# The order of the groups of products in a residual block: conv 1's outer group of each half put ahead of conv 2's inner group

### What is the reference?

```python
identity = x                                   # (32, 64, 56, 56)
out = relu(bn(conv3x3(x, w1), g1, b1, m1, v1)) # the kernel calls it hidden
out = bn(conv3x3(out, w2), g2, b2, m2, v2)
return relu(out + identity)
```

### Which lines change?

TensorE runs, for each half of a step, conv 1's outer products of image s and then conv 2's inner ones of image s-1; before, it was the other way round. VectorE and ScalarE run the same operations on the same tiles in another order: the low and high parts of `x_outer` move from the end of a step to the following one, `hidden`'s second half is written in the same step as its first, and the three splits of `hidden` follow one another. In steps 0 and 1 the weights of conv 2 are prepared in other places, and in step N (the last image) TensorE does both outer groups of image N-2 before the inner ones of image N-1. The waits follow: one of them, of `sum_hidden`, is dropped from image 2 on, and one is added in the last image.

```diff
--- before.py
+++ after.py
@@ -409,7 +409,8 @@
                 rows = hidden_rows(half)
 
                 dve.wait_ge(hidden_ready, 2 * n + (2 if half is None else half + 1))
-                wait(dve, inner[2], 4 * n)
+                if not isinstance(n, int) or n < 2:
+                    wait(dve, inner[2], 4 * n)
                 nc.vector.tensor_tensor(t_inner[:, 0, rows], hid_data[:, 0, rows, 0:WQ], hid_data[:, 1, rows, 0:WQ],
                                         ALU.add).then_inc(th_ready["t1"], 1)
 
@@ -426,6 +427,8 @@
 
                 if is_step(n, 0):
                     dve.wait_ge(hidden_ready, 2)
+                if is_step(n, N - 1):
+                    dve.wait_ge(hidden_ready, 2 * n + half + 1)
                 wait(dve, hlo_ready["outer"], n)
                 nc.vector.tensor_tensor(t_outer[:, :, rows], hid_cols[:, :, rows, 0:WQ],
                                         hid_cols[:, :, rows, 1:WQ + 1], ALU.subtract).then_inc(th_ready["outer"], 1)
@@ -445,76 +448,68 @@
                     sum_hidden(N - 1, 0)
                     difference_hidden(N - 1, 0)
                     outer_hidden(N - 1, 0)
+                    join(2, N - 2, 1, before_conv2(N - 2))
+                    outer_hidden(N - 1, 1)
+                    sum_hidden(N - 1, 1)
+                    difference_hidden(N - 1, 1)
                     split_hidden("t1", N - 1, kl % 2, 0)
                     split_hidden("t2", N - 1, kl % 2, 0)
-                    sum_hidden(N - 1, 1)
-                    difference_hidden(N - 1, 1)
-                    join(2, N - 2, 1, before_conv2(N - 2))
                     split_hidden("outer", N - 1, kl % 2, 0)
-                    outer_hidden(N - 1, 1)
                     split_hidden("t1", N - 1, kl % 2, 1)
                     split_hidden("t2", N - 1, kl % 2, 1)
+                    split_hidden("outer", N - 1, kl % 2, 1)
                     join(2, N - 1, 0, before_conv2(N - 1))
-                    split_hidden("outer", N - 1, kl % 2, 1)
                     return
 
                 if is_step(s, 0):
 
                     join(1, 0, 0, (2, -2))
+                    low_weights(dve, 1)
                     difference_x(1, 1)
                     join(1, 0, 1, (2, -2))
-                    low_weights(dve, 1)
+                    outer_x(1, 1)
                     split_x("inner", 1, 1)
-                    outer_x(1, 1)
                     scale_filters_2()
-                    return
-                if is_step(s, 1):
-
-                    outer_hidden(0)
-                    join(1, 1, 0, (2, -1))
                     dve.wait_ge(w2_scaled, 1)
                     double_inner_filters(dve, 2, chain(dve, prep[2]))
-                    join(1, 1, 1, (2, -1))
+                    return
+                if is_step(s, 1):
+
                     sum_hidden(0)
+                    join(1, 1, 0, (2, -1))
+                    outer_hidden(0)
                     difference_hidden(0)
                     difference_x(2, 2)
+                    low_weights(dve, 2)
+                    join(1, 1, 1, (2, -1))
                     split_hidden("outer", 0, 0)
-                    outer_x(2, 2)
                     split_x("inner", 2, 2)
                     join(2, 0, 0, before_conv2(0))
-                    low_weights(dve, 2)
-                    split_x("outer", 2, 2)
-                    return
+                    outer_x(2, 2)
+                    return
+                if ahead:
+                    difference_x(s + 1, ka)
                 if last:
                     sum_hidden(s - 1)
+                    difference_hidden(s - 1)
                 if there_is(s, s - 2):
                     join(2, s - 2, 1, before_conv2(s - 2))
                 if last:
-                    difference_hidden(s - 1)
+                    outer_hidden(s - 1)
+                if now:
+                    split_x("outer", s, k)
+                    join(1, s, 0, (2, s - 2))
                 if last:
                     split_hidden("t1", s - 1, kl % 2)
-                if now:
-                    join(1, s, 0, (2, s - 2))
-                if last:
                     split_hidden("t2", s - 1, kl % 2)
-                if last:
-                    outer_hidden(s - 1)
-                if ahead:
-                    difference_x(s + 1, ka)
+                    split_hidden("outer", s - 1, kl % 2)
                 if now:
                     join(1, s, 1, (2, s - 2))
-
                 if ahead:
                     outer_x(s + 1, ka)
-                if last:
-                    split_hidden("outer", s - 1, kl % 2)
-                if ahead:
                     split_x("inner", s + 1, ka)
-
                 if last:
                     join(2, s - 1, 0, before_conv2(s - 1))
-                if ahead:
-                    split_x("outer", s + 1, ka)
 
             run(dve, step)
 
@@ -621,14 +616,13 @@
                     residual(N - 1, kl, 0)
                     high_hidden("t1", N - 1, kl % 2, 0)
                     high_hidden("t2", N - 1, kl % 2, 0)
-                    relu_hidden(N - 1, 1)
                     high_hidden("outer", N - 1, kl % 2, 0)
-                    relu_out(N - 2, 0)
-                    copy_sum(2, N - 1, 0)
                     high_hidden("t1", N - 1, kl % 2, 1)
                     high_hidden("t2", N - 1, kl % 2, 1)
                     residual(N - 1, kl, 1)
+                    relu_out(N - 2, 0)
                     high_hidden("outer", N - 1, kl % 2, 1)
+                    copy_sum(2, N - 1, 0)
                     relu_out(N - 2, 1)
                     copy_sum(2, N - 1, 1)
                     return
@@ -646,44 +640,44 @@
 
                     copy_sum(1, 1, 0)
                     copy_sum(1, 1, 1)
-                    high_hidden("outer", 0, 0)
-                    residual(0, 0, 0)
                     act.wait_ge(w2_scaled, 1)
                     double_outer_filters(2)
-                    residual(0, 0, 1)
+                    residual(0, 0, 0)
+                    high_weights(2)
+                    high_hidden("outer", 0, 0)
                     high_x("inner", 2, 2)
                     relu_hidden(1, 0)
-                    high_weights(2)
+                    residual(0, 0, 1)
                     copy_sum(2, 0, 0)
-                    high_x("outer", 2, 2)
+                    relu_hidden(1, 1)
                     copy_sum(2, 0, 1)
                     return
+                if now:
+                    high_x("outer", s, k)
                 if last:
-                    relu_hidden(s - 1, 1)
+                    high_hidden("t1", s - 1, kl % 2)
                 if now:
                     copy_sum(1, s, 0)
                 if last:
-                    high_hidden("t1", s - 1, kl % 2)
+                    high_hidden("t2", s - 1, kl % 2)
                 if there_is(s, s - 2):
                     relu_out(s - 2, 0)
                 if last:
-                    high_hidden("t2", s - 1, kl % 2)
-                if last:
+                    high_hidden("outer", s - 1, kl % 2)
                     residual(s - 1, kl, 0)
                 if now:
                     copy_sum(1, s, 1)
                 if there_is(s, s - 2):
                     relu_out(s - 2, 1)
-                if last:
-                    high_hidden("outer", s - 1, kl % 2)
-                    copy_sum(2, s - 1, 0)
-                    residual(s - 1, kl, 1)
                 if ahead:
                     high_x("inner", s + 1, ka)
                 if now:
                     relu_hidden(s, 0)
-                if ahead:
-                    high_x("outer", s + 1, ka)
+                if last:
+                    residual(s - 1, kl, 1)
+                    copy_sum(2, s - 1, 0)
+                if now:
+                    relu_hidden(s, 1)
                 if last:
                     copy_sum(2, s - 1, 1)
 
@@ -778,6 +772,7 @@
 
                     for half in range(2):
                         outer_products(2, N - 2, k % 2, half)
+                    for half in range(2):
                         inner_products_2(N - 1, half, half)
                     return
                 if is_step(s, 0):
@@ -805,8 +800,8 @@
                     pe.wait_ge(tx_ready["outer"], 2)
                     for half in range(2):
                         outer_products(1, 1, 1, half)
-                    pe.wait_ge(prep[2], 3)
-                    for half in range(2):
+                        if half == 0:
+                            pe.wait_ge(prep[2], 3)
                         inner_products_2(0, half)
                     pe.wait_ge(wlo_ready[2], 1)
                     return
@@ -822,12 +817,12 @@
                         pe.wait_ge(hlo_ready["outer"], s if is_step(s, N + 1) else s - 1)
                         outer_products(2, s - 2, k % 2, half)
                 for half in range(2):
+                    if now:
+
+                        pe.wait_ge(xlo_ready["outer"], s - 1)
```

(31 more changed lines are left out.)

### Where does the old version spend its time?

The page is one execution under the profiler, slowest core; times in us unless marked ns, Lnnn a source line. Parts: engine busy times, 40 slices in busy tenths (PEclk is TensorE's granted clock), DMA queues, the critical chain, the costliest instruction groups (busy, mean ns, idle before and its releaser), DMA issues.

```text
span 572.9 us, 8992 instructions
## 1 busy us (share of the span) xinstructions
PE 566.1 (99%) x3050; PEld 541.5 (95%) x3050; DVE 543.3 (95%) x465; ACT 493.2 (86%) x744; POOL 30.4 (5%) x41
## 2 busy tenths in 40 slices
PE   8999999999999999999999999999999999999997
PEld 4679999999999999999999999999999999999997
DVE  6999999999999999999999999999999999999985
ACT  4689888899888889888899888998888998888895
POOL 3000000000000000000000000000000000000000
PEclk9999999999999999999999999999999999999999
DMA  8735444545435554445554445554355554351013
GB/s 296 191 100 171 144 108 152 145 144 166 148 91 148 165 144 154 125 122 144 158 159 139 119 142 144 144 171 145 92 153 156 144 161 140 103 146 56 29 56 113
DMA packets 31407, 79.20 MB, mean 138 GB/s; under 512 B 2592, under 2 KB 19104, under 8 KB 31392
## 3 DMA queue, kind: packets, MB, share of 16 engines
q1 hardware_dynamic: 26784, 66.05, 31.7%
q0 software_dynamic: 4464, 12.89, 14.7%
q10 hardware_dynamic: 144, 0.07, 0.1%
HBM read 53.31 MB, written 25.69 MB: 138 GB/s over the span
## 4 chain that ended last, share of the span: by engine, by line
PE 95%; DMA 2%; DVE 1%; issue 1%; ACT 0%; SPq 0%; DVEq 0%
PE psum L708 95%; DMA x_inner<-x_dram 2%; DVE psum L404 0%; DVE x_outer L382 0%; DVE x_lo L390 0%; ACT x_hi L538 0%; DVE w_lo L198 0%; DVE out_sb L345 0%; ACT out_sb L608 0%; SPq L247 0%; SPq L269 0%; DVE t_outer L430 0%; DVEq L144 0%
## 5 line engine op out<-in xcount | busy, mean ns | idle before, releaser
L708 PE MATMUL psum<-x_hi,w_hi 128*128 128x420 f32 x488 | 168.8, 346 | 1.4 <-DVE w_lo L198 1.4
L708 PE MATMUL psum<-x_hi,w_lo 128*128 128x420 f32 x488 | 166.1, 340 | 0.0
L708 PE MATMUL psum<-x_lo,w_hi 128*128 128x420 f32 x488 | 165.8, 340 | 0.0
L404 DVE TENSOR_TENSOR psum<-psum,z 128x784 f32<-128x784 f32 (+1 forms) x128 | 126.8, 991 | 3.7 <-ACT hidden L578 1.6
L708 PEld LDWEIGHTS psum<-x_hi,w_hi 128*128 128x128 f32 x488 | 91.5, 188 | 7.5 <-issue 5.0
L708 PEld LDWEIGHTS psum<-x_lo,w_hi 128*128 128x128 f32 x488 | 91.7, 188 | 0.5
L708 PEld LDWEIGHTS psum<-x_hi,w_lo 128*128 128x128 f32 x488 | 91.7, 188 | 0.4
L708 PE MATMUL psum<-h_hi,w_hi 128*128 128x392 f32 x256 | 87.2, 341 | 0.0
L708 PE MATMUL psum<-h_lo,w_hi 128*128 128x392 f32 x256 | 87.2, 341 | 0.0
L708 PE MATMUL psum<-h_hi,w_lo 128*128 128x392 f32 x256 | 87.2, 340 | 0.0
L578 ACT ACTIVATE hidden<-psum,bias,half_inv 64x56 f32<-64x56 f32 (+2 forms) x128 | 84.6, 687 | 2.5 <-PE psum L708 1.2
(11 more groups left out here) (66 smaller groups left out, 805.7 us busy)
## 6 DMA issues: line engine op xcount, KB each, us to landing
x_sb<-x_dram SPq DMA_DIRECT2D x32, 814.0 KB, 4.8
out_dram<-out_sb SPq DMA_DIRECT2D x63, 392.0 KB, 2.8
x_inner<-x_dram SPq DMA_DIRECT2D x31, 406.0 KB, 3.2
x_inner<-x_dram POOLq DMA_DIRECT2D x31, 406.0 KB, 5.1
out_dram<-out_sb SPq DMA_DIRECT2D x2, 196.0 KB, 2.3
z<-w_dram SPq DMA_DIRECT2D x1, 384.0 KB, 3.6
out_sb<-w_dram SPq DMA_DIRECT2D x1, 384.0 KB, 6.3
bn<-params_dram ACTq DMA_DIRECT2D x1, 68.0 KB, 3.8
```

The costliest lines, as they stand in the source:

```text
L404: nc.vector.tensor_tensor(psum[:, half, EVEN:ODD + 1, 0:width], t1, z[:, half, :, 0:width], ALU.add).then_inc(joined[conv], 1)
L708: ins = nc.tensor.matmul(sums, w[:, i, far, :], t[:, j0:j1, 0:WQ], start=not onto and at == 0, stop=at == len(todo) - 1, skip_group_check= ...
```

### What were the times without the change?

| | |
|---|---|
| median of 3 runs | 574.03 us (573.83 to 574.92) |
| profiled execution | 574.53 us, span 572.9 us |
| TensorE (PE) busy | 566.1 us, 99% |
| VectorE (DVE) busy | 543.3 us, 95% |
| ScalarE (ACT) busy | 493.2 us, 86% |
| PE and DVE busy in the 120 us from 180 to 300 us | 120.0 and 116.8 us |
| GpSimd (POOL) busy | 30.4 us, 5% |
| granted TensorE clock | 1.0 of full speed |
| HBM | 79.20 MB moved, 138 GB/s over the span |

### Did it help?

The edit saved 1.4% of the run time.

The changed kernel takes 565.88 us (median of 6 runs, 565.70 to 566.15) where the kernel before takes 574.13 us: a ratio of 0.9855, 95% interval 0.9843 to 0.9868. That is 8.25 us less. The prediction was 569.0 us with a range from 566.0: the direction is right, the gain is larger than forecast and lies just outside the range.

What follows compares the result with a forecast made beforehand. The prediction took TensorE to bound the kernel, with VectorE close behind. It summed 574.0 - 5.0 (stalls) - 0.5 (start) + 0.5 (last image) = 569.0 us, range 566.0 to 573.8.

Steps and rivals of the forecast that it cites:

- TensorE is the bound and only small stalls can be won: Whole kernel: TensorE has 95% of the chain of waits, unbroken from 35.77 us; only small stalls inside the matmul stream winnable.
- Both stalls go, 5.0 us: First matmuls of the next step and of conv 2's second inner group: both stalls should go, minus 5 us together.
- VectorE's wait for hidden's second half sets its pace: VectorE, each step: its 0.43 us wait for hidden (13.0 us in 30) sets its pace and would stop doing so.
- TensorE's new order lets this happen: TensorE's step: conv 1's outer group ahead of conv 2's inner one lets ScalarE write hidden's second half 2.1 us earlier.
- The start: "0.5 us": Start: TensorE waits 1.4 us for w_lo; low weights come earlier, x_outer of image 2 later; only 0.5 us gain counted.
- The last image: "0.5 us of loss": Last image: no PE idle time to be won, so 0.5 us of loss was added.
- The way to a slower kernel (582 us, a new wait in the step): VectorE meets a new 0.7 us wait per step, becomes the bound; 30 steps add about 8 us: 582 us; slower 0.11.

### Why was the prediction right in direction and too small in size?

**The main cause of the measured time.** In a steady step TensorE needs 17.11 us for its 96 matmuls and took 17.36, because two of its groups started late: the first of a step (0.13 us lost), which waits for VectorE's last join, and the second inner group of conv 2 (0.11 us), which waits for ScalarE's second residual. The change removes both, 0.248 us x 28 steady steps = 6.9 us of the 8.5 us by which the trace got shorter; of the rest, 1.5 us is won in the first three steps and 0.1 us in the last image. The two losses don't simply add up: when only the residual was moved ahead of ScalarE's copies of conv 2's first-half sum in the kernel before, the step became 0.11 us longer, not shorter.

The first of these waits closes a loop (a chain of waits that leads from one step back to the same place of the next, so that its length is a floor for the step). TensorE's first outer group of conv 2 releases ScalarE's copy to out_sb; that copy lets VectorE join the first half of conv 1, 5.65 us into the step at the earliest; from there VectorE runs without a gap to its last join, and that releases TensorE's next step. In the kernel before that stretch is 11.58 us, and 5.65 + 11.58 + 0.15 us (296.20 to 296.35) = 17.38 us, the step:

```profile
283.69 0.83 ACT L613 ACTIVATE out_sb<-psum 128x784 f32<-128x784 f32 x1 [0.70 <-PE psum L708]
...
284.62 1.04 DVE L404 TENSOR_TENSOR psum<-psum,z 128x840 f32<-128x840 f32 x1
...
295.23 0.97 DVE L404 TENSOR_TENSOR psum<-psum,z 128x784 f32<-128x784 f32 x1
```

A second loop of the same length runs through hidden: ScalarE writes its second half behind TensorE's last group, VectorE's sum of hidden waits for that and starts 2.00 us into the step, and from there too VectorE has no gap up to its last join, which ends at 17.23.

In the kernel after the first stretch takes 9.84 us (280.61 to 290.45), because VectorE does the difference of x (0.89 us) and the column differences of hidden (1.76 us) ahead of the join and the low part of t1 (0.91 us) behind it; the last join ends 0.91 us before TensorE's next step begins at 291.36:

```profile
280.61 1.03 DVE L404 TENSOR_TENSOR psum<-psum,z 128x840 f32<-128x840 f32 x1
...
289.48 0.97 DVE L404 TENSOR_TENSOR psum<-psum,z 128x784 f32<-128x784 f32 x1
```

That this stretch sets the step was shown by moving one operation of 1.70 us (the low part of x_outer) from ahead of the join to behind it in the changed kernel: the stretch became 11.56 us, the step 17.33 us and the time 572.2 us instead of 565.9. The second wait shows in these rows, the second residual and the group that needs it, before and then after:

```profile
290.95 0.94 ACT L548 ACTIVATE psum<-x_inner 128x392 f32<-128x392 f32 x2
...
292.03 0.41 PE L708 MATMUL psum<-ti_hi,w_hi 128*128 128x392 f32 x1
```

```profile
286.57 0.92 ACT L543 ACTIVATE psum<-x_inner 128x392 f32<-128x392 f32 x2
...
289.24 0.34 PE L702 MATMUL psum<-ti_hi,w_hi 128*128 128x392 f32 x1
```

Before, the group begins 0.14 us after the residual ends (291.89); after, 1.75 us (287.49). That TensorE's order is what this wait needed is argued from the traces. What was not shown is a kernel with TensorE's old order and both stalls gone; whether there is one stays open.

**"TensorE is the bound and only small stalls can be won": right.** After the change TensorE's step is its matmuls back to back. The Trainium skill ("TensorE: Matmul & The Clock Gate", section "Wait — 56ns, not 53.3ns?") gives N / 2.4 GHz plus about 2.5 ns between the starts of two matmuls, 166 ns for 392 columns as an estimate. The trace doesn't agree: 178 ns at full clock, in both kernels, and 192 ns for 420 columns, for which the same formula gives 178 ns as an estimate. The measured spacing is the floor here.

**"Both stalls go, 5.0 us": right in kind, too small.** This is the term that was mis-sized. The prediction took for each stall only what the first matmul's record is longer (11 ns x 248 = 2.7 us) and doubled it. It left out the later start of that matmul itself, which no duration holds: 0.05 us at the start of a step and 0.036 us at the other place. From starts to starts the stalls are about 0.13 and 0.11 us, and the steady steps gave 6.9 us. In all the forecast was 5.0 us less and the traces show 8.5: 1.9 us of the difference lie in this term, 1.0 in the start and 0.6 in the last image.

**"VectorE's wait for hidden's second half sets its pace": half right.** With hidden's second half written earlier in the kernel before, that wait vanished and the step stayed at 17.37 us, since the loop through the copy to out_sb has the same length. In the changed kernel the early write is needed all the same: moved back behind the copies of conv 2's second-half sum, it made the kernel 585.3 us. The prediction named one loop where two of equal length had to be opened. It estimated the joins and the residuals over 1 us ahead of need after the change: the last join is 0.91 us ahead, the second residual 1.75.

**"TensorE's new order lets this happen": right, as one half of a pair.** TensorE's order alone took 602.9 us, since ScalarE then waited for the inner sum that had moved back and VectorE for ScalarE. VectorE's and ScalarE's orders alone took 756.6 us. What TensorE's order adds is a later deadline for the second residual. It is now asked for when the last group begins, 15.0 us into the step, and it is done at about 13.25. With TensorE's old order and only the difference of x moved on VectorE, the stall at the start of the step vanished and the one at that residual grew: 572.8 us, a gain of 1.2 us.

**The start: "0.5 us".** It was 1.5 us by the third step. TensorE's 1.4 us wait for the low weights of conv 2 went, and step 2 begins 1.97 us earlier; the later x_outer of image 2, for which the prediction took off 0.9 us, can have cost no more in step 2 than the 0.48 us by which that step is longer. No run took the start by itself, and its size is uncertain: three kernels of the experiments have the first steps of the kernel before, and in their traces step 2 begins at 34.97 to 35.27 us instead of 35.77; three have those of the kernel after, and there it begins at 33.59 to 33.89 us. So the earlier begin of step 2 is worth between 1.1 and 2.2 us.

**The last image: "0.5 us of loss".** The trace shows none: 30.27 against 30.38 us from the last full step's start to the end of the last matmul.

**The way to a slower kernel (582 us, a new wait in the step)** was real, though the whole change doesn't take it. With TensorE's order alone VectorE waited 0.7 us in each step (20.4 us in 29) for ScalarE's high part of the inner x, and the kernel took 602.9 us.

### What carries over to other kernels?

Where an engine is busy 100% of the time by its records, count its instructions in a fixed stretch and take stalls from starts to starts: a late start is in no duration. If the step is still longer than the engine's own work, write down each loop from its last wait back to itself with the measured times. When two loops have the same length, opening one wins nothing. Work that stands behind a late gate (here a join that can't start before 5.65 us into the step) is best moved ahead of it, into time that the engine spends anyway. Orders of several engines belong together: test the whole, and don't judge it by one engine's part.

### What was not expected of the hardware?

TensorE's granted clock fell after a short pause, and after the same pause in another kernel it did not. In the kernel with hidden's second half written earlier, TensorE stood still for 2.7 us in the last image, and then:

```profile
561.43 0.40 PE L708 MATMUL psum<-ti_hi,w_lo 128*128 128x392 f32 x1
561.63 0.53 PE L708 MATMUL psum<-ti_lo,w_hi 128*128 128x392 f32 x1
561.96 0.53 PE L708 MATMUL psum<-ti_hi,w_hi 128*128 128x392 f32 x1
```

From 561.63 the matmuls start 0.33 us apart instead of 0.18. A window of the same kernel shows the granted clock (the figure before the DMA share):

```profile
561.50:564.50 3.00, 3.00 (x11) 3.00 (x10) 3.00 (x5) 1.71 (x4) 0.00 (x0) 0.51 0.39 136
```

So the clock was at the lower of its two levels, 1.2 GHz, for about 3.3 us, and the starts of 10 matmuls lay 0.15 us further apart than at full clock: in this execution the wait of 2.7 us cost about 1.5 us on top. A kernel that differs from this one only in the residual's place, ahead of ScalarE's copies, has the same wait of 2.7 us at the same place, and in its trace the clock stayed at full speed behind it:

```profile
561.00:564.00 3.00, 3.00 (x18) 3.00 (x17) 3.00 (x5) 2.36 (x6) 0.00 (x0) 1.00 0.39 139
```

Against the kernel before, its last image lost 3.1 us where the other's lost 4.4. What decides between the two wasn't shown. The Trainium skill ("TensorE: Matmul & The Clock Gate", section "What's actually happening") says that the throttled state is the default and that activity releases it. The trace agrees as far as it goes: 0.51 right behind the pause, and from 565 to 568 us, with TensorE busy all along, 1.00 again. In the kernel with TensorE's old order under the new orders of the other engines, with two pauses of about 2 us in each step, the granted clock was 0.94 on average from 280 to 400 us:

```profile
280.00:400.00 120.00, 98.62 (x497) 93.48 (x495) 88.70 (x74) 76.88 (x118) 4.33 (x5) 0.94 0.36 106
```

In the kernels before and after, TensorE has no pause in its steady steps, and the clock stays at full speed.
